# Projections and transposes in every second chunk, sharing a bank with the output norm

### What is the reference?

```python
h = relu(layernorm(x))
# layer 0: scores clipped to +-10, masked to -10, softmax inside key chunks of 256, chunks summed
q, k, v = h @ WqT + bq, h @ WkT + bk, h @ WvT + bv
scores = where(mask == 0, -10, clip(q kT / sqrt(64), -10, 10))
ctx = einsum('bhnjc,bhjcd->bhnd', softmax(scores, axis=-1), vc)   # per key chunk, summed
x = x + layernorm(ctx @ WoT + bo + h) * gamma + beta
# layer 1: GAT
h = relu(layernorm(x));  q = h @ W
e = where(adj > 0, leaky_relu(e_src[i] + e_dst[j]), -9e15)
x = x + elu(softmax(e) @ q)
```

### What was edited?

The q/k projections stand in every second chunk from 8 to 22 of each head pair (before: eight chunks in a row), the transposes of h in the even chunks 24 to 38 of the batch (before 40 to 47), the output norm in the odd chunks 15 to 29 (before the even ones 24 to 38); in the chunks in which both kinds occur they use `pj` in turn. The rows of the next h are made one per chunk (before three), those of o too (before two). VectorE does its part of the norm between the two clips of a chunk. Between the layers: the maximum across partitions is made by a transpose, a reduction and a matmul in `pj`; six of the eight last context projections stand in chunks 24 to 29 of the last 32; the sum over h comes from ScalarE's copy of the transposes, and the mean is made within the second layer's first tiles.

```diff
-    POST = 3 * NCH
+    QK, TURN, POST, NEXT_H = 8, 24, 15, 20
+    def every_second(c, begin, count):
+        k, rest = divmod(c - begin, 2)
+        return k if not rest and 0 <= k < count else None
+    def posts_ahead(b, cc):
+        return G_WO * (b - 1) + min(G_WO, (cc - POST) // 2 + 1)
+    EARLY = G_WO * (IB - 1) // IB
...
 # GpSimd
-            if pr == 1 and b == B - 1 and c == PEAK + 2:
-                pool.wait_ge(s.dmax_ready, 1)
-                pool.sem_inc(waited, 1)
-                nc.gpsimd.partition_all_reduce(s.top[:], s.dmax[:], P, RMAX).then_inc(s.top_ready, 1)
-            if pr == 1 and 20 <= c < 20 + G_WO:
-                add_bias(b, c - 20)
+            k = every_second(c, 12, G_WO)
+            if pr == 1 and k is not None:
+                add_bias(b, k)
...
 # ScalarE, behind(ch)
-            if c // NCH == 2 and (pr == 0 or nxt):
-                k = c % NCH
+            k = every_second(c, QK, G_QK)
+            if k is not None and (pr == 0 or nxt):
...
+            k = every_second(cc, TURN, G_TR)
+            if k is not None and not nxt:
+                act.wait_ge(behind_ready, j_tr(b, first) + k + 1)
+                nc.scalar.activation(hT[:, k % KT, (k // KT) * IW:(k // KT + 1) * IW], pj[:], ACT.Copy,
+                                     accum_out=s.h_part[:, k % KT, k // KT:k // KT + 1]).then_inc(behind_free, 1)
-                for t in range(3 * (c - 19), min(3 * (c - 18), NT)):
-                    make_h(t)
+                make_h(cc - NEXT_H)
-            k = (ch % C_B - POST) // 2
-            if (ch % C_B - POST) % 2 == 0 and 0 <= k < G_WO and not first:
+            k = every_second(cc, POST, G_WO)
+            if k is not None and not first:
...
+                at, turned = every_second(cc - 1, QK, G_QK), every_second(cc - 1, TURN, G_TR)
+                act.wait_ge(behind_free, (j_qk1(b, first) + at if turned is None else j_tr(b, first) + turned) + 2)
                 post(k, pj[:])
...
 # VectorE
-            if ib == 2 and (pr == 0 or nxt):
-                dve.wait_ge(hi_ready, (2 * b + pr + 1) * G_QK + k + 1)
-                low_half(k, 1 - pr, pj[:]).then_inc(behind_free, 1)
-            if pr == 1 and ib == 1:
-                dve.wait_ge(behind_ready, j_tr(b, first) + k + 1)
-                move_hT(k, pj[:]).then_inc(behind_free, 1)
+            g = every_second(c, QK, G_QK)
+            if g is not None and (pr == 0 or nxt):
+                dve.wait_ge(hi_ready, (2 * b + pr + 1) * G_QK + g + 1)
+                low_half(g, 1 - pr, pj[:]).then_inc(behind_free, 1)
+            g = every_second(ch % C_B, TURN, G_TR)
+            if g is not None and nxt:
+                dve.wait_ge(behind_ready, j_tr(b, first) + g + 1)
+                move_hT(g, pj[:]).then_inc(behind_free, 1)
...
             if ch < CHUNKS:
                 c = ch % C_PR
                 for i in range(JC):
                     clip(JC * ch + i, c // NCH, (JC * c + i) % NT)
+                    if i == 0 and ch >= 3:
+                        post_behind(ch - 3)
...
             if 3 <= ch < CHUNKS + 3:
-                post_behind(ch - 3)
                 normalise(ch - 3)
...
 # TensorE
+        def ahead(c):
...
+            if c == PEAK + 1:
+                pe.wait_ge(behind_free, j_tail + 2)
+                pe.wait_ge(s.dmax_ready, 1)
+                nc.tensor.transpose(pj[0:4, 0:P], s.dmax[:], ident[:]).then_inc(s.peak_turned, 1)
+            if c == SCALE:
+                pe.wait_ge(s.diagonal_ready, 1)
+                for k in range(4):
+                    last = nc.tensor.matmul(pj[k * DH:(k + 1) * DH, 0:4], ones[0:4, :], s.diagonal, start=True, stop=True)
+        def second_layer(c):
...
+            g = c - PEAK
+            if 0 <= g < EARLY:
+                wait_context(B - 1, g // 2)
...
+                project_context(g).then_inc(behind_ready, 1)
 # TensorE, behind(ch)
-            if ib == 2 and (pr == 0 or nxt):
+            cc = ch % C_B
+            k = every_second(c, QK, G_QK)
+            if k is not None and (pr == 0 or nxt):
                 j = j_qk0(b, first) if pr else j_qk1(b, first)
+                if pr == 0 and b and cc > POST:
+                    pe.wait_ge(pair_done, posts_ahead(b, cc - 1))
                 pe.wait_ge(behind_free, j + k + 1)
                 project_qk(1 - pr, k, pj[:]).then_inc(behind_ready, 1)
-            if pr == 1 and ib == 1:
-                if k == 0 and b:
-                    pe.wait_ge(pair_done, G_WO * b)
+            k = every_second(cc, TURN, G_TR)
+            if k is not None:
+                if b:
+                    pe.wait_ge(pair_done, posts_ahead(b, cc - 1))
                 pe.wait_ge(h_ready, (b + 1) * NT + 4 * (k // KT) + 4)
                 pe.wait_ge(behind_free, j_tr(b, first) + k + 1)
                 turn_h(k, pj[:]).then_inc(behind_ready, 1)
...
-        make_mean()
-        for g in range(G_WO):
+        for g in range(EARLY, G_WO):
             wait_context(B - 1, g // 2)
             project_context(g, tail_bank(g)).then_inc(behind_ready, 1)
```

More of the change, by code:

```diff
@@ L64, in __init__ @@
             self.wv[:, 0, k * 4 * nt:(k + 1) * 4 * nt].rearrange("p (h t) -> p h t", h=4) for k in range(4)]
+        self.h_part = self.wqk[:, 3 * f + 232:3 * f + 240].rearrange("p (a b) -> p a b", a=kt)
+        self.peak, self.diagonal = self.wqk[0:4, 3 * f + 240:3 * f + 241], self.wqk[0:4, 3 * f + 244:3 * f + 248]
         self.sd = self.wv[:, 1, 0:8 * nt].rearrange("p (t h) -> p t h", t=nt)
@@ L76, in __init__ @@
         self.mean_made, self.mean_moved = sem("s_mean_made"), sem("s_mean_moved")
+        self.peak_turned, self.peak_taken = sem("s_peak_turned"), sem("s_peak_taken")
+        self.diagonal_ready, self.top_spread = sem("s_diagonal_ready"), sem("s_top_spread")
         self.h_summed = sem("s_h_summed")
@@ L315, in load_ring, with stack_behind @@
             sp.dma_start(xr[:, k % RING, :, :], rows_of(x, b - 1)[:, 2 * k:2 * k + 2, :]).then_inc(xr_in[k % RING], 16)
[L317 to L322, removed]
+        def stack_behind(t0, halves):
             sp.wait_ge(behind_free, halves + 1)
@@ L328, in stack_behind @@
             stack_k(slice(0, N // 2), k_begun)
-            load_pairs(3, 4)
             sp.wait_ge(scores_ready, t0 + 4 * NT)
@@ L332, in stack_behind @@
             stack_q(slice(3 * IW, N), q_stacked)
-            load_pairs(4, G_WO)
         def batch(b, first, nxt):
@@ L341, in batch @@
             if not first:
-                for k in range(RING):
+                for k in range(G_WO):
                     load_ring(b, k)
-            stack_behind(2 * JC * b * C_PR, j_qk1(b, first) + G_QK, b)
+            stack_behind(2 * JC * b * C_PR, j_qk1(b, first) + G_QK)
             if not nxt:
@@ L355, in batch @@
             if nxt:
-                stack_behind(JC * (2 * b + 1) * C_PR, j_qk0(b, first) + G_QK, 0)
+                stack_behind(JC * (2 * b + 1) * C_PR, j_qk0(b, first) + G_QK)
         sp.wait_ge(group_free, 4 + G_TR + G_QK)
@@ L367, in _ @@
         sp.wait_ge(behind_free, j_tail + 1)
-        sp.wait_ge(s.h_summed, KT)
         sp.dma_start(last_x, rows_of(x, B - 1)).then_inc(last_x_in, 16)
@@ L426, in _ @@
             add_tiles(ch)
-            k = (ch % C_B - POST - 1) // 2
-            if b and (ch % C_B - POST) % 2 and 0 <= k < G_WO:
+            k = every_second(ch % C_B, POST + 1, G_WO)
+            if b and k is not None:
                 add_beta(b, k)
-            if pr == 1 and b == B - 1 and c == PEAK + 2:
-                pool.wait_ge(s.dmax_ready, 1)
-                pool.sem_inc(waited, 1)
-                nc.gpsimd.partition_all_reduce(s.top[:], s.dmax[:], P, RMAX).then_inc(s.top_ready, 1)
-            if pr == 1 and 20 <= c < 20 + G_WO:
-                add_bias(b, c - 20)
+            k = every_second(c, 12, G_WO)
+            if pr == 1 and k is not None:
+                add_bias(b, k)
         for ch in range(CHUNKS - 4, CHUNKS):
@@ L517, in behind @@
                 make_rstd(2 * b + 1, rstd_x)
-            if pr == 0 and 19 <= c < 25:
-                if c == 19:
+            cc = ch % C_B
[4 more added lines that the diff above has]
+                                     accum_out=s.h_part[:, k % KT, k // KT:k // KT + 1]).then_inc(behind_free, 1)
+            if NEXT_H <= cc < NEXT_H + NT:
+                if cc == NEXT_H:
                     act.wait_ge(shift_ready, b + 2)
-                for t in range(3 * (c - 19), min(3 * (c - 18), NT)):
-                    make_h(t)
-            k = (ch % C_B - POST) // 2
-            if (ch % C_B - POST) % 2 == 0 and 0 <= k < G_WO and not first:
+                make_h(cc - NEXT_H)
+            k = every_second(cc, POST, G_WO)
+            if k is not None and not first:
                 if k == 0:
                     act.wait_ge(shift_o_ready, b)
-                    act.wait_ge(behind_free, j_qk1(b, first) + G_QK + 1)
                 else:
                     act.wait_ge(pair_done, G_WO * (b - 1) + k)
```

(134 more changed lines are left out.)

### What did one profiled run look like?

The page is one execution under the profiler, slowest core; times in us unless marked ns, Lnnn a source line. Parts: engine busy times, 40 slices in busy tenths (PEclk is TensorE's granted clock), DMA queues, the critical chain, the costliest instruction groups (busy, mean ns, idle before and its releaser), DMA issues.

```text
span 4221.3 us, 110421 instructions
## 1 busy us (share of the span) xinstructions
PE 4080.1 (97%) x48140; PEld 1497.8 (35%) x48140; DVE 3375.1 (80%) x3684; ACT 2548.0 (60%) x4285; POOL 1939.1 (46%) x1105
## 2 busy tenths in 40 slices
PE   6999999999999999999999998899999999999998
PEld 2334334334334333333333333333333333333332
DVE  7776776786786786786786786989898988989898
ACT  6887887887887887787787786332323232222310
POOL 1787787686687687686687686000000000000000
PEclk8999999999999999999999999999999999999999
DMA  8012022022022022022022031312112120202021
GB/s 284 19 34 59 22 64 59 22 64 59 16 70 59 11 75 59 3 83 59 2 84 59 2 87 44 109 48 65 56 46 81 26 86 21 81 21 81 21 69 23
DMA packets 261457, 235.75 MB, mean 56 GB/s; under 512 B 141808, under 2 KB 230256, under 8 KB 254832
## 3 DMA queue, kind: packets, MB, share of 16 engines
q1 hardware_dynamic: 260976, 228.70, 18.7%
HBM read 140.31 MB, written 38.01 MB: 42 GB/s over the span
## 4 chain that ended last, share of the span: by engine, by line
PE 68%; DVE 20%; ACT 7%; issue 3%; POOL 1%; SPq 0%; DMA 0%; DVEq 0%; POOLq 0%
PE s_bank L878 24%; PE s_bank L937 15%; PE s_bank L1662 14%; DVE s_stacks L1481 9%; PE s_bank L1666 7%; DVE s_tiles L669 5%; PE s_bank L947 4%; ACT s_tiles L472 3%; PE s_bank L1606 2%; ACT s_part L496 2%; PE s_bank L1630 1%; DVE s_stats L1452 1%; DVE s_part L682 1%; PE s_bank L870 1%; DVE s_stats L630 1%
## 5 line engine op out<-in xcount | busy, mean ns | idle before, releaser
L389 POOL TENSOR_TENSOR s_tiles<-s_tiles 128x1024 f32<-128x1024 f32 x512 | 1221.7, 2386 | 681.8 <-PE s_bank L947 506.1
L1481 DVE SCALAR_TENSOR_TENSOR s_stacks<-s_tiles,s_wv,s_limit 128x2048 f32<-128x2048 f32 x512 | 1184.8, 2345 | 125.2 <-PE s_bank L1666 121.7
L472 ACT ACTIVATE s_tiles<-s_tiles 128x1024 f32<-128x1024 f32 x1024 | 1057.3, 1055 | 292.2 <-DVE s_tiles L669 278.3
L669 DVE SCALAR_TENSOR_TENSOR s_tiles<-s_bank,s_limit 128x1024 f32<-128x1024 f32 x1024 | 1201.5, 1215 | 28.7 <-PE s_bank L878 27.8
L878 PE MATMUL s_bank<-s_stacks 128*32 128x512 f16 x16384 | 987.6, 380 | 22.6 <-DVE s_tiles L669 17.1
L937 PE MATMUL s_bank<-s_tiles,s_v 128*32 128x512 f32 x8192 | 973.5, 593 | 27.9 <-DVE s_part L682 21.0
L1662 PE MATMUL s_bank<-s_stacks,s_v 128*32 128x512 f32 x8192 | 978.0, 595 | 19.5 <-DVE s_stacks L1481 19.5
L878 PEld LDWEIGHTS s_bank<-s_stacks 128*32 128x32 f16 x16384 | 445.6, 97 | 600.8 <-issue 144.6
L682 DVE TENSOR_TENSOR s_part<-s_bank,s_part 128x512 f32<-128x512 f32 x448 | 308.9, 690 | 400.5 <-ACT s_part L496 398.9
L496 ACT ACTIVATE s_part<-s_bank 64x512 f32<-64x512 f32 x1024 | 606.5, 592 | 32.2 <-POOL s_ctxT L397 12.0
L1303 POOL PARTITION_ALL_REDUCE s_top<-s_dmax x7 | 2.8, 398 | 1334.2 <-DVE s_dmax L1470 1164.3
(11 more groups left out here) (122 smaller groups left out, 2515.2 us busy)
## 6 DMA issues: line engine op xcount, KB each, us to landing
s_stacks<-s_stacks SPq DMA_DIRECT2D x256, 128.0 KB, 2.3
s_tiles<-s_rows SPq DMA_DIRECT2D x32, 1024.0 KB, 6.7
s_h<-x SPq DMA_DIRECT2D x32, 512.0 KB, 5.8
s_h<-x SPq DMA_DIRECT2D x8, 2048.0 KB, 9.4
s_o<-x SPq DMA_DIRECT2D x8, 2048.0 KB, 8.9
s_o<-x SPq DMA_DIRECT2D x32, 512.0 KB, 4.3
out<-s_o SPq DMA_DIRECT2D x32, 512.0 KB, 3.8
a_xr<-x SPq DMA_DIRECT2D x56, 256.0 KB, 3.1
```

The lines of the kernel that those rows point to most:

```text
L389: nc.gpsimd.tensor_tensor(both[:, ch % 2, :, :], e[:, s, :, :], e[:, s + 1, :, :], ALU.add).then_inc(both_ready, 1)
L472: nc.scalar.activation(tile, tile, ACT.Exp, scale=float(D) ** -0.5).then_inc(p_ready, 1)
L669: nc.vector.scalar_tensor_tensor(e[:, slot(at), :, :], sc[:, 2 * (jt % 2):2 * (jt % 2) + 2, :], -EDGE, spread(limit[:, jt % NT, ib * IW:(i ...
L1481: nc.vector.scalar_tensor_tensor(p[:, jt % PB, :], r[:, n, :], q[:, n, jt:jt + 1], mask[:, jt, :], ALU.max, ALU.mult).then_inc(p_ready, 1)
```

### How fast was the old version?

| what | value |
|---|---|
| median of 3 runs | 4223.49 us (4221.73 to 4223.79) |
| the profiled execution | 4223.35 us, span 4221.3 us |
| TensorE (PE) busy | 4080.1 us, 97% |
| VectorE (DVE) busy | 3375.1 us, 80% |
| ScalarE (ACT) busy | 2548.0 us, 60% |
| GpSimd (POOL) busy | 1939.1 us, 46% |
| mean granted TensorE clock | 0.994 |
| chain that ended last | PE 68%, DVE 20%, ACT 7%, issue 3% |

### Did it help?

The edit hardly moved the run time (+0.22%).

The changed kernel takes 4231.99 us in the median (4228.21 to 4234.46, 16 runs) against 4222.84 us (4220.73 to 4225.41, 16 runs): a ratio of 1.0022 with a 95% interval of 1.0015 to 1.0029. It is slower, by 9.2 us.

What follows compares the result with a forecast made beforehand. TensorE was taken to bound the first layer where it carries a projection, but not everywhere. From 4223.5 us, 20 less within the layer and 19 less between the layers gave about 4184 us, range 4155 to 4208.

Steps and rivals of the forecast that it cites:

- the one on the bank: First layer, shared pairs: the bank turning over from projection to norm and back halves the gain of at most 39 us to 20.
- a gain of 39 us: First layer: norm pairs stand 0.70 us above TensorE's need, 5.6 us over eight pairs; at most 39 us over seven batches.
- The way to the other side: Shared pairs of seven batches: the bank's round trip makes TensorE wait 1 us extra each, 56 us, ending at 4260; slower 0.08.
- the gain of the averaging: First layer: a projection or transpose beside each norm puts TensorE's and ScalarE's surplus in the same pair, at most 39 us.
- the second reason for halving the gain: First layer: where transposes, norms and the next input's rows meet, ScalarE is nearly full anyway; 20 us expected.
- Between the layers: Between the layers: a transpose and small matmul replace GpSimd's reduction, and six of eight context projections leave the tail; together 19 us.
- 15 less 2 in the last chunks: Before the second layer: TensorE's 15.0 us wait for GpSimd's sums goes, less 2 us for longer chunks holding the context projections.
- 6 in the tail: Tail between the layers: six of eight context projections with their additions and statistics leave it, an estimated 6 us.

### Why was the prediction wrong?

Forecast were 4184 us (4155 to 4208); the kernel took 4232.0, slower by 9.2 us where it was forecast 39 faster. The main cause is the round trip of the one PSUM bank. The change lets projections or transposes and the output norm use that bank in turn, and ScalarE writes the norm last in its step, behind two exponentials and a row of h; VectorE waits 1.43 us for it, and TensorE waits for VectorE 56 times, 92.5 us in all. With ScalarE's writing moved ahead of the exponentials and nothing else changed, these waits were 27.1 us and the kernel took 4172.8 us, 59.2 less.

- **The step that failed** is the one on the bank: that its turning over "within each pair" would take half of a gain of 39 us, so that "20 us" would be left. With the changes between the layers alone the kernel took 4213.5 us, so the new order within the layer cost 18.5 us instead. The step was sized without putting the operations of one turn behind each other. They are sum 1.0, inversion 1.8 with its logarithm, exponentials 2.0, a row of h 0.6, writing 1.0, scaling and adding 1.4 us, all of it between a sum on TensorE and the bank's return to it, 8.0 us after that sum began. Transposes and scores take TensorE another 2.3 us until the next sum, so that a pair of chunks took 10.3 us, where a norm pair had taken 8.5.
- **The way to the other side was named with the right mechanism and too small.** The bank's round trip was given as the strongest way to a slower kernel: 1 us of waiting in each of 56 shared pairs, and 4260 us. Measured were 1.65 us a pair. That the kernel lost 9.2 us and not far more is the gain of the averaging, which this sum left out.
- **That TensorE's spare time in the norm's chunks can be filled with projections and transposes holds where the bank comes back in time, and was undersized.** Forecast were 20 us, half of a bound of 39 that was taken from the eight norm pairs of a batch alone. With ScalarE's writing moved ahead the kernel took 4172.8 us, and with the changes between the layers alone 4213.5: so placed, the new order is worth 40.7 us, with 27.1 us of the waits still in it. In the changed kernel batches 2 to 7 are 2.7 to 3.0 us longer in spite of 92.5 / 7 = 13.2 us of waits, so all else in them is about 10 us faster. That is an estimate, as part of these waits stands in place of others: those of TensorE for VectorE's normalisations and clips, 38.1 us in the kernel before, are all but gone. The first batch, without a norm, gains 3.5 us.
- **That ScalarE is nearly full in the shared pairs** was given as the second reason for halving the gain. It isn't what bound them: ScalarE was busy 19.24 of 22 us there in the changed kernel; with its writing moved and the same work it is almost full, 21.58 of 22, and a pair then takes 8.97 us.
- **Between the layers the mechanisms were right and the size was double.** Alone, these changes give 9.4 us (4213.5), forecast were 19. Forecast were 15 less 2 in the last chunks and 6 in the tail behind them. The wait of 13.2 us behind GpSimd's reduction is gone and the tail is 6.4 us shorter. But the last 16 chunks, which now hold six context projections, gave only 5.2 us with these changes alone and 6.9 in the changed kernel; one new wait of 3.0 us stands in them, another of 3.8 in the tail. And the second layer's beginning, where VectorE is full, takes 4.2 us longer, which the forecast had at nothing.
- **Splitting VectorE's two clips**, with its part of the norm between them, was no cost: with that part put back behind both the kernel took 4244.8 us, 12.8 more.

Left open is how much of the 92.5 us a place of the norm outside the bank would save: with the norm in SBUF VectorE's two operations were 1.81 us longer in a pair, VectorE was full, and the kernel took 4213.6 us.

### What carries over to other kernels?

When two kinds of work take turns in one buffer, write down the ring before the sum of the loads: every operation between one owner's release and the next, in the order in which each engine's queue holds them. If the ring is longer than the pair of chunks, the busy shares of all engines fall together, and no engine's load explains it; then look in the ring for the operation that stands in its engine's queue behind work that nobody in the ring waits for, and move it ahead. Here that was one block of ScalarE's step, worth 59 us.

### What did the runs show of the hardware?

- An operation of VectorE with two inputs in SBUF waited for the GpSimd operation that was running. The same scaling and addition of 128x512 numbers took 698 and 692 ns with one operand in PSUM, and 1841 and 1358 ns in the mean with both in SBUF, while GpSimd added tiles beside it. One addition took 0.70 us with GpSimd idle. Three others ended 0.55 to 0.56 us after the end of the GpSimd operation that ran as they began: 1172.12 + 2.32 = 1174.44 behind 1173.89, 1174.55 + 1.59 = 1176.14 behind 1175.59, and 1163.22 + 1.39 = 1164.61 behind 1164.05. They waited it out, they didn't share. GpSimd waited in its turn: its addition that began at 1173.86, while VectorE's ran, took 1.73 us, and the same one at 1170.27, with no such operation on VectorE, 1.28. That is what the Trainium skill says in "SBUF — State Buffer", section "SBUF: two separate sides": the port pair that the two engines share "is an **exclusive lock**, not a bandwidth split", which concerns VectorE's operations with two SBUF inputs beside a GpSimd operation that reads SBUF. The trace agrees, by the three ends above and the longer GpSimd operation.
- GpSimd's reduction across partitions showed 0.39 us busy in the trace of the kernel before, at 2598.45 us, and GpSimd's next operation began at 2608.20, with 9.4 us of idle time that the profile puts down to nothing it shows. So its busy time doesn't show its price. That the gap is the reduction's is inferred: with a transpose, a reduction on VectorE and a matmul in its place, TensorE's wait of 13.2 us behind it was gone (0.5 left).
